# Stacked attentions: row maxima split on VectorE, turned by a bf16 product and sent SBUF to SBUF on ScalarE's queue

**Profiler page.** How to read it: one execution, slowest core, us unless ns; L and a number is a source line. 1 busy time by engine, 2 the same in 40 slices (tenths; PEclk the granted TensorE clock), 3 DMA queues, 4 the chain that set the end, 5 groups by cost and what they waited for, 6 DMA issues and landing times. The chain is left out here.

```text
span 5734.9 us, 85033 instructions
## 1 busy us (share of the span) xinstructions
PE 4325.9 (75%) x24860; PEld 2916.8 (51%) x24861; DVE 2981.3 (52%) x8555; ACT 2069.7 (36%) x4644; POOL 1403.6 (24%) x1617
## 2 busy tenths in 40 slices
PE   5777399964964999998555837777979999995706
PEld 3554144432742777776344725554656666662305
DVE  5665466641433555555663246665216556555486
ACT  3666033321211555554111203333114444442371
POOL 4554122213022000000775513333100000000061
PEclk8999566667987999999777978998989999997958
DMA  4342311222226000000104953332000000001001
GB/s 119 81 89 56 102 43 42 44 89 81 64 66 204 7 4 6 6 4 6 70 7 104 263 138 74 76 76 59 0 24 7 6 4 5 5 0 46 0 0 59
DMA packets 216212, 306.32 MB, mean 53 GB/s; under 512 B 36983, under 2 KB 173007, under 8 KB 207794
## 3 DMA queue, kind: packets, MB, share of 16 engines
q1 hardware_dynamic: 177970, 258.19, 17.1%
q0 software_dynamic: 27648, 36.18, 2.6%
q10 hardware_dynamic: 10368, 9.44, 0.5%
HBM read 192.44 MB, written 140.12 MB: 58 GB/s over the span
## 5 line engine op out<-in xcount | busy, mean ns | idle before, releaser
L481 DVE TENSOR_REDUCE L1nmax<-L1score 128x2 f32<-128x512 f32 x256 | 175.0, 684 | 236.0 <-PE L1score L376 236.0
L1746 POOL DMA_INDIRECT x_slots<-L1fh,L1fslot_of x256 | 255.7, 999 | 79.3 <-issue 79.0
L1047 DVE TENSOR_REDUCE L3nmax<-L3score 128x1 f32<-128x512 f32 x256 | 174.2, 681 | 163.7 <-PE L3score L373 163.7
L314 ACT COPY L3pT<-L3ptp 128x512 f32<-128x512 f32 x256 | 150.2, 587 | 280.7 <-PE L3ptp L389 280.4
L1632 PE MATMUL L3fb<-L3fdownT,x 128*128 128x256 f32 x384 | 88.2, 389 | 216.3 <-DVE x L1600 216.1
L1055 ACT ACTIVATE L1prob<-L1score,L1nmax 128x256 f32<-128x256 f32 x512 | 239.7, 479 | 15.0 <-issue 15.0
L2390 DVE TENSOR_REDUCE L0fnmax<-L0fscore 128x2 f32<-128x512 f32 x256 | 173.5, 686 | 128.7 <-PE L0fscore L2564 121.3
L2385 DVE CUSTOM_DVE_ANT_0 L0masked<-L0score,L0maskrows 128x256 f32<-128x256 f32 x512 | 192.5, 420 | 68.3 <-issue 65.1
L2485 ACT ACTIVATE L0fprobT<-L0ftscore 128x512 f32<-128x512 f32 x256 | 149.4, 599 | 206.6 <-PE L0ftscore L2581 204.5
L489 PE MATMUL L1work<-L1stream,L1wkv 128*128 128x256 f32 x512 | 125.4, 389 | 125.7 <-DMA L1stream<-in_ctxT 123.4
L155 POOL TENSOR_TENSOR L3rstd<-L3mv,eps 128x2 f32<-128x2 f32 x48 | 9.4, 196 | 843.7 <-DVE L3mv L188 843.7
(11 more groups left out here) (510 smaller groups left out, 11620.5 us busy)
## 6 DMA issues: line engine op xcount, KB each, us to landing
L1fwgu<-in_L1fwgu SPq DMA_DIRECT2D x64, 384.0 KB, 3.6
L0ks<-k_parts SPq DMA_DIRECT2D x96, 128.0 KB
L1fwd<-in_L1fwd SPq DMA_DIRECT2D x64, 192.0 KB, 4.1
L2ks<-k_parts SPq DMA_DIRECT2D x96, 128.0 KB
x_slots<-L1empty SPq DMA_DIRECT2D x8, 1344.0 KB, 15.4
L1fxs<-x_slots SPq DMA_DIRECT2D x64, 168.0 KB, 4.1
m_slots<-L0fnothing SPq DMA_DIRECT2D x9, 1024.0 KB, 11.3
moe0rows<-m_slots SPq DMA_DIRECT2D x72, 128.0 KB, 2.0
```

The costliest lines, as they stand in the source:

```text
L314: nc.scalar.copy(pT[p][:, :, :].rearrange("p a b -> p (a b)"), ptp[:, :]).then_inc(S["pT_copied"], 1)
L481: return nc.vector.tensor_reduce(nmax[:, p, :], bank[:, :].rearrange("p (t k) -> p t k", t=QT), AX.X, ALU.max, negate=True)
L1047: return nc.vector.tensor_reduce(nmax[:, p, 0:1], bank[:, :], AX.X, ALU.max, negate=True)
L1746: nc.gpsimd.indirect_dma_start(dram["x_slots"], bass.IndirectOffsetOnAxis(slot_of[par][:, t, k:k + 1], 0), h[par][:, t, :], None, bounds_c ...
```

**Old kernel.**

| what | value |
|---|---|
| measured, median of 3 | 5749.39 us |
| the profiled execution's own time, span | 5737.1 us, 5734.9 us |
| busy: PE, DVE, ACT, POOL | 4325.9, 2981.3, 2069.7, 1403.6 us |
| L0, 80 to 563 us: PE, DVE, ACT, POOL busy; granted clock | 365.17, 288.93, 329.37, 253.08 us; 0.92 |
| L0f, 683 to 1224 us: the same | 513.37, 331.41, 192.21, 137.78 us; 0.69 |
| L2, 3457 to 3982 us: the same | 410.53, 337.34, 187.23, 190.13 us; 0.93 |
| issue of one store of the maxima's parts on SyncE's queue | 0.28 us |
| one of the four GpSimd steps that split the maxima | 0.66 to 0.72 us |
| VectorE's small operations: reciprocal 128x8, memset 128x1 | 0.20 us, 0.06 us |
| turned scores waiting for the maxima's load, L2 | 9.1 us in 5 waits |

**Task.**

```python
scores = jnp.einsum('bhsk,bhtk->bhst', Q, K) * scale        # 16 heads of 16 (L0, L2) or 8 (L0f)
attn   = jax.nn.softmax(scores, axis=-1)                    # exp(scores - row maximum) / sum; L0 with a mask
ao     = jnp.einsum('bhst,bhtv->bhsv', attn, V)
out    = ao.transpose(0, 2, 1, 3).reshape(B, S, D) @ wo + bo   # then gated and added to x, or routed on (L0f)
```

**Change tried.**

- VectorE splits the maxima while they lie on 128 partitions (four operations on 128 x 2 x 8 elements, after head 7 and head 15), in place of GpSimd's four steps on 8 x 256.
- TensorE turns all three parts at once by a bf16 product with a bf16 identity; the result lies on partitions M0 to M0+31 of `epi`. It does so a step later (h = 1 and 9).
- ScalarE copies it to bf16 and issues three transfers from SBUF straight into `qs` (steps 2 and 10). The stores and loads of the maxima leave SyncE's queue; k is still stored and loaded before q there.
- The first output job of L0f moves from step 9 to 10.

```diff
-                    store_tops(1, batch(i, k))
-                    load_tops(1, batch(i, k))
                     if k + 3 < BATCH:
                         stream(batch(i, k + 3))
                     if p:
                         store_parts("k", batch(i, k + 2))
                         load_stack("k", batch(i, k + 2))
-                    if a:
-                        store_tops(0, batch(i, k + 1))
-                        load_tops(0, batch(i, k + 1))
                     if p:
                         store_parts("q", batch(i, k + 2))
                         load_stack("q", batch(i, k + 2))
...
-                def split_tops(g, n):
-                    pool.wait_ge(S["tops_copied"], 2 * n + g + 1)
-
-                    wait(pool, S["tops_stored"], 16 * (2 * n + g))
-                    for r in range(4):
-                        split_step(r, pool, add, mrow[:, :], mleft[:, :], [mpart[:, i, :] for i in range(3)],
-                                   S["tops_link"], 3 * (2 * n + g), S["tops_split"])
...
+                def split_tops(g, b):
+                    n, rnd, buf = b
+                    count = 4 * (2 * n + g)
+                    top = nmax[buf][:, :, 8 * g:8 * g + 8]
+
+                    dve.wait_ge(S["row_max"], 16 * n + 8 * g + 8)
+                    wait(dve, S["tops_filled"], 2 * n + g)
+                    nc.vector.tensor_copy(mpart[:, :, 0:8], top).then_inc(S["tops_link"], 1)
+                    dve.wait_ge(S["tops_link"], count + 1)
+                    nc.vector.tensor_tensor(mleft[:, :, :], top, mpart[:, :, 0:8], ALU.subtract
+                                            ).then_inc(S["tops_link"], 1)
+                    dve.wait_ge(S["tops_link"], count + 2)
+                    nc.vector.tensor_copy(mpart[:, :, 8:16], mleft[:, :, :]).then_inc(S["tops_link"], 1)
+                    dve.wait_ge(S["tops_link"], count + 3)
+                    nc.vector.tensor_tensor(mpart[:, :, 16:24], mleft[:, :, :], mpart[:, :, 8:16], ALU.subtract
+                                            ).then_inc(S["tops_link"], 1)
...
                             row_max(h, batch(i, k + 1))
+                            if h % 8 == 7:
+                                split_tops(h // 8, batch(i, k + 1))
...
-                    wait(act, S["tops_split"], 2 * n + g)
-                    nc.scalar.copy(mrow[:, :], epi[0:8, 0:SEQ]).then_inc(S["tops_copied"], 1)
+                    nc.scalar.copy(mrows[g][M0:M0 + 32, :], epi[M0:M0 + 32, 0:SEQ]).then_inc(S["tops_copied"], 1)
+
+                def send_tops(g, b):
+                    n, rnd, buf = b
+                    act.wait_ge(S["tops_copied"], 2 * n + g + 1)
+                    for r in range(3):
+                        act.dma_start(qs[buf][M0 + r:M0 + r + 1, 8 * g:8 * g + 8, :],
+                                      mrows[g][M0 + 8 * r:M0 + 8 * r + 8, :]).then_inc(S["tops_in"][buf], 16)
...
-                        if h == 0:
+                        if h == 1:
                             copy_tops(1, c)
+                        if h == 2:
+                            send_tops(1, batch(i, k))
...
-                        if h == 8 and a:
+                        if h == 9 and a:
                             copy_tops(0, c + 1)
+                        if h == 10 and a:
+                            send_tops(0, batch(i, k + 1))
...
-                    pe.wait_ge(S["row_max"], 16 * n + 8 * (g + 1))
+                    pe.wait_ge(S["tops_link"], 4 * (2 * n + g + 1))
...
-                        mm = nc.tensor.transpose(epi[0:8, t * P:(t + 1) * P], nmax[buf][:, t, 8 * g:8 * g + 8],
-                                                 keep["ident"][:, :])
+                        mm = nc.tensor.matmul(epi[M0:M0 + 32, t * P:(t + 1) * P], mpart[:, t, :], identb[:, :],
+                                              start=True, stop=True)
...
-                                              epi_at=spread([9, 10, 11, 13, 14, 15])))
+                                              epi_at=spread([10, 11, 12, 13, 14, 15])))
```

More of the change, by code:

```diff
@@ L2162, in stacked_attention @@
         nmax = [sb(f"nmax{i}", [P, QT, H]) for i in range(3)]
-        mrow, mleft, mpart = sb("mrow", [8, SEQ]), sb("mleft", [8, SEQ]), sb("mpart", [8, 3, SEQ], BF16)
+        mleft, mpart = sb("mleft", [P, QT, 8]), sb("mpart", [P, QT, 32], BF16)
+        mrows, identb = [sb(f"mrows{i}", [P, SEQ], BF16) for i in range(2)], sb("identb", [P, P], BF16)
         probT = [sb(f"probT{i}", [P, 512]) for i in range(2 * G)]
@@ L2174, in stacked_attention @@
         parts_dram = {n: dram[f"{n}_parts{HD}"] for n in "qk"}
-        tops_dram = dram["top_parts"]
         bufs = dict(sb=sb, pro=pro, epi=epi, o=o, v=v, whole=whole)
@@ L2291, in _ @@
                         load_stack(which, batch(0, k))
-                store_tops(0, batch(0, 0))
-                load_tops(0, batch(0, 0))
                 iterations(sp, body)
@@ L2310, in split_ready @@
                         split_matrix(r, pool, add, which, n)
-                def split_tops(g, n):
-                    pool.wait_ge(S["tops_copied"], 2 * n + g + 1)
-                    wait(pool, S["tops_stored"], 16 * (2 * n + g))
-                    for r in range(4):
-                        split_step(r, pool, add, mrow[:, :], mleft[:, :], [mpart[:, i, :] for i in range(3)],
-                                   S["tops_link"], 3 * (2 * n + g), S["tops_split"])
                 def body(i, k, a, p, e):
                     c = 3 * i + k
-                    split_tops(1, c)
                     if p:
@@ L2326, in body @@
                             split_ready("q", c + 2)
-                    if a:
-                        split_tops(0, c + 1)
                     if k + 3 < BATCH:
@@ L2341, in _ @@
                 rstds(2)
-                split_tops(0, 0)
                 if fns.get("bias"):
@@ L2453, in _ @@
                     nc.vector.memset(v[b][:, :, :, HD + 1:VW], 0.0)
-                    ins = nc.vector.memset(ks[b][M0:M0 + 3, :, :], 1.0)
-                ins.then_inc(S["setup"], 1)
+                    nc.vector.memset(ks[b][M0:M0 + 3, :, :], 1.0)
+                nc.vector.memset(mpart[:, :, :], 0.0)
+                nc.vector.tensor_copy(identb[:, :], keep["ident"][:, :]).then_inc(S["setup"], 1)
                 dve.wait_ge(S["weights"], 16 * len(fns["weights"]))
@@ L2471, in _ @@
                     row_max(h, batch(0, 0))
+                    if h % 8 == 7:
+                        split_tops(h // 8, batch(0, 0))
                 iterations(dve, body)
@@ L2547, in _ @@
                 copy_tops(0, 0)
+                send_tops(0, batch(0, 0))
                 iterations(act, body)
@@ L2572, in turned_scores @@
                     if h % 8 == 0:
-                        pe.wait_ge(S["tops_in"][buf], 16 * (2 * rnd + h // 8 + 1))
+                        pe.wait_ge(S["tops_in"][buf], 48 * (2 * rnd + h // 8 + 1))
                     if mask:
@@ L2681, in _ @@
                     scores(h, batch(0, 0))
-                    if h == 8:
+                    if h == 9:
                         turn_tops(0, batch(0, 0))
@@ L3222 @@
             dram[f"{n}_parts{dim}"] = nc.dram_tensor(f"{n}_parts{dim}", [3, 3, dim, 16, SEQ], BF16, kind="Internal").ap()
-    dram["top_parts"] = nc.dram_tensor("top_parts", [3, 2, 3, 8, SEQ], BF16, kind="Internal").ap()
     for n in ("m_slots", "m_results"):
```

**Forecast.** It took no engine as full in L0 and L2, where TensorE waits once per batch for q, and L0f as TensorE-bound. Terms -52 (L0), +16 (ScalarE), +9 (L2), -3 (L0f) gave about -30 us: 5719 us, range 5675 to 5755.

**After the run.** New time over old: 1.012, so slower.

The changed kernel took 5814.68 us (median of 4 runs, 5813.08 to 5819.66) against 5747.48 us before: a ratio of 1.012, 95% interval 1.0102 to 1.0137, 67 us slower. The profiled execution has a span of 5817.9 us against 5734.9 us, 83 us more: the profiled execution of the kernel before was among its shortest.

A forecast was written before the change was run, and what follows sets the result against it.

The forecast's parts named there:

- The step that failed: ScalarE: six issues per batch of some 0.28 us, 1.7 us; about 16 us felt, in L0.
- q leaves earlier in L0: L0: q's store no longer waits 5.1 us behind the maxima; 3 to 4 us gained per batch, 52 us in the sum.
- VectorE's split: VectorE: eight chained small operations per batch, 1.2 us; in L2 half lies before q's split, 9 us lost.
- L2: the wait for q stays: L2: q's store already issues 0.23 us after its split, so nothing is gained and the 87.5 us wait stays.
- L0f's start: L0f: maxima no longer queue behind the zero fills, the next batch's q still does; 0 to 5 us gained.
- The slower outcome that was forecast: q's store queues behind k's load, VectorE and ScalarE work felt in all three stages: about 5790 us; slower given 0.12.

**Why the prediction was wrong.**

**The main cause.** Six issues of transfers per batch on ScalarE's queue, 0.627 us each, 60 us in each of three stages, stand in front of exponentials and mask seeds that TensorE needs. With the same transfers issued by SyncE's queue the kernel took 5702.0 us in place of 5814.7; with one issue per group in place of three, 5730.7; and the kernel before with only such transfers added, 5803.0 in place of 5746.

**The step that failed.** The prediction priced an issue at 0.28 us, 1.7 us of ScalarE per batch, 16 us in all, felt in L0 alone. The 0.28 us was that of another transfer, the old store of the maxima (8 partitions to DRAM, on SyncE's queue; issue ns min/median/max, first and last start):

```profile
L2257 SPq DMA_DIRECT2D top_parts<-L0mpart x32: 272/278/331, 76.6 to 546.2; - x32
```

The new one, from 8 partitions to one row of SBUF, takes 0.627 us on ScalarE and 0.638 us on SyncE: the form of the transfer, not the queue, made it longer, and no row of before showed that form. Six make 3.8 us per batch. Why this form costs more than twice the old one stays open. It was felt in all three stages: with the issues on ScalarE and not on SyncE, L0 was 85 us longer, L0f 28 and L2 12. The Trainium skill ("DMA: Bandwidth & Descriptors", section "Issuing engines are not separate DMA queues") says that issuing on several engines saves only the sequencer's time, usually small beside the transfer; here that small time, on an engine that others wait for, was most of the loss.

**It was felt at more than its length.** In L0 the issues last 60 us and cost 85. ScalarE itself stood 40.5 us behind them:

```profile
ACT L0raw L2487 <- issue: 23.4, 15, 1.9
...
ACT L0probT L2475 <- issue: 17.1, 13, 1.5
```

Behind one group of three TensorE waited 1.59 and 1.02 us for seeds, and right after that its granted clock was 0.50, 1.2 GHz, where it had been 1.00, 2.4 GHz, before the group: the value product of 16 matmuls took 1.94 us in place of 1.07. The granted clock over L0 was 0.92 before, 0.82 after, 0.93 with the issues on SyncE's queue, and TensorE's busy time there 365, 414 and 363 us: the same products took some 50 us more. The Trainium skill ("TensorE: Matmul & The Clock Gate", Part 1) says that a gate sets the array's clock by how busy the array has been lately; the trace agrees, in that half-clock products follow these waits. The prediction had no term for this. The missing pause for q is not the main reason: with one issue per group, where that pause was gone as well, the clock in L0 was 0.89. Whether it has a small share is not shown.

**q leaves earlier in L0: right, but hardly any of it reached L0's length.** The store of q now follows its split by 0.03 us in place of 5.1, and TensorE's wait for q in L0 fell from 75.1 to 4.8 us. The prediction booked 52 us for it, 3 to 4 us in each of 15 batches. It read the 75.1 us as the time that TensorE stood, but they add waits of weight loads and of products over the same stretches; the products alone waited 53.9 us, so 52 us were nearly all of it and not "most of the 75.1". And the pause moved: in the kernel with one short issue per group, where q is just as early, L0 was only 1.6 us shorter than before (it also bears two issues per batch and VectorE's split, so that q's share by itself was not measured). There and in the changed kernel TensorE waits, about once per batch, for VectorE to take k's projection out of the PSUM tile `pro`, before it can turn the normalised x of the batch after next (line 2827 is VectorE's last instruction of that copy). These are waits in L0 of the changed kernel (who waits, for whom: us in total, times, longest):

```profile
PE L0pro L508 <- DVE scratch L2827: 37.4, 13, 5.1
```

In the whole kernel before, loads and products together waited 11.5 us for it; with one issue per group 52.7 us; with the sends on SyncE's queue, where q is still late, 16.7 us.

**VectorE's split: right in kind, undersized.** The prediction said 1.2 us of VectorE per batch, of which 9 us in all would be felt, in L2. VectorE's busy time rose by 2.3 us per batch in L0 (288.93 to 326.46 us), 1.2 in L0f and 1.5 in L2. Cutting three of its four operations gave back about 19 us (5795.2 us in place of 5814.7), mostly in L0 and L0f, where the prediction had booked nothing. In L0 a 128x16 operation of 0.17 us often lasted over 1 us, beside an operation of GpSimd, as in this timeline of the changed kernel:

```profile
217.44 1.27 POOL L531 TENSOR_TENSOR x<-x,L0bo 128x512 f32 x1
217.53 1.21 DVE L2370 TENSOR_TENSOR L0mleft<-L0nmax,L0mpart 128x16 f32<-128x16 f32 x1
```

VectorE's operation ends 0.03 us after GpSimd's. The Trainium skill ("SBUF — State Buffer", section "SBUF: two separate sides") says that the two share a port pair that one holds for its whole instruction, and that a VectorE operation with two SBUF inputs is among those that need it, against a GpSimd operation that reads SBUF; the trace agrees, for both operations here read SBUF.

**L2: the wait for q stays: right.** The wait was 56.4 us in place of 87.5 in the changed kernel, but 86.2 with the sends on SyncE's queue and 86.5 with one issue per group. So the rest of the change left it as it was, as forecast; why it shrank with the six issues on ScalarE is not shown (in the kernel before with such transfers added it rose to 104.3). The stage was 4.2 us shorter where 9 us more were forecast, and 16.2 us shorter with the sends on SyncE's queue. What is gone there is a wait that the prediction didn't name, that of the old f32 turn for the row maxima (in L2 before):

```profile
PE L2epi L2621 <- DVE L2nmax L2390: 20.9, 16, 1.5
```

It stays in the kernel before with transfers added. That the turn a step later removed it is likely; no run changes that alone.

**L0f's start: right.** The products' wait for the maxima behind the zero fills, 35.6 us in all, became one for q, 34.1 us in all. That moved nothing by itself. The stage's 23.6 us came from the issues and the split, since with the sends on SyncE's queue it was 4.1 us shorter than before.

**The slower outcome that was forecast.** The prediction gave 0.12 to an end above the kernel before, 5790 us, if q's earlier store only queued behind k's load (under 1 us per batch gained in L0) and the VectorE and ScalarE work was felt in all three stages. The second half came true, and more strongly. The first came true in size, 1.6 us in the stage, but not for its reason: q did land early, and TensorE then waited for something else.

**What the rest of the change is worth.** With the sends on SyncE's queue it is 44 us faster than before: 15 us less in L0, 4 in L0f, 16 in L2. How much of L0's 15 us is q is not shown: q was still stored 3.6 to 4.0 us after its split in the two batches looked at, but TensorE's products waited 29.9 us for it in place of 53.9. That this kernel lies near the forecast of 5719 us is luck: the forecast had 52 us in L0 and a loss in L2.

**What to carry to other kernels.**

An issue of a transfer is work on the queue that issues it, though no busy time shows it: price it by a row of the same form of transfer, and count how many stand in front of work that another engine waits for. Put issues on a queue that nobody waits for, or merge them: one instruction of 24 rows cost 0.73 us, three of 8 rows 1.9 us. And when a wait once per batch is removed, look for what had been hidden behind the same pause before booking it as a gain.

**What was not expected of the hardware.**

- A transfer from 8 SBUF partitions to one SBUF row takes 0.627 us to issue on ScalarE's queue and 0.638 us on SyncE's, where the load of the maxima from DRAM to three rows took 0.24 us and their store 0.28 us.
- TensorE's granted clock over L0 was 0.92 with one wait for q per batch, of 3.6 us on average (53.9 us in 15 waits); 0.89 with that wait nearly gone and two issues per batch on ScalarE; 0.86 with six issues added to the kernel before; and 0.82 with the wait gone and six issues. In the place looked at, the stretch at 0.50 stood right behind two waits of 1.6 and 1.0 us close together. The runs don't separate the shares further.
